# Attention's values product: three bf16 parts of V against two fp16 parts of the probabilities becomes plain fp32, four heads side by side

## The chip, the cores and the metric

The kernel runs on one core of one Trainium2 chip. The metric is device time in microseconds (us), the median of some runs; lower is better. The kernel before takes 2604.44 us (three runs, 2602.36 to 2609.08).

The engines are named as in the profile: PE (TensorE, matmuls; PEld is its weight load), DVE (VectorE), ACT (ScalarE), POOL (GpSimd), and SP, whose queue issues most DMAs. PE's clock is reported as the granted share of 2.4 GHz; its two levels are 1.2 and 2.4 GHz.

## The reference

One "macaron" layer on x of shape (16, 512, 256), all in fp32:

```python
x = x + 0.5 * ffn(layernorm(x))          # 16 experts, top 2, plus 2 shared experts
x = x + attention(layernorm(x))
x = x + 0.5 * ffn(layernorm(x))

def attention(x):                        # 16 heads of 16, B = 16, S = 512
    q, k, v = heads(x @ Wq + bq), heads(x @ Wk + bk), heads(x @ Wv + bv)
    scores = q @ k.T / 4 + bias          # 8 heads look back, 8 look forward: triangular mask
    out = softmax(scores) @ v            # with a slope on the distance (ALiBi)
    return out @ Wf + bf
```

The mask halves the work: of the 4 x 4 tiles of 128 x 128 scores of a head, 10 are computed, so a head's values product covers 4 + 3 + 2 + 1 = 10 tiles, or 1280 columns of 128 keys each.

## The kernel before, in words

The program is written out in full by a planner. `schedule()` lists every piece of work with a due time, a cost, what it needs and what buffers it takes; `Plan.run` plays the five queues against each other and fixes the order in which each engine works through its pieces. The engines then follow that order and wait on semaphores. So an engine that waits for one piece holds back all that stand behind it on that engine.

The span has five stages. First the layer-0 feed-forward of 6 batches with their expert tiles. Then attention, batch after batch (16 of them), each beside other work: the layer-0 feed-forward and tiles of the other 10 batches beside the first 5, only the layer-1 feed-forward of the batch before beside the middle 7, and the layer-1 tiles of 11 batches beside the last 4. Last come the tiles of the last 5 batches and the gathers and stores.

Attention of a batch, before the change, in 8 pairs of heads:

- `qk` and `v` project the normalised x. Their operands are fp32r halves (`token_product`, three products for one). Q and K are split in bf16 parts and written by DMA into `q_stack` and `k_stack`, so that one bf16 product gives a score of full accuracy.
- `row` (L993, mask L997): scores with queries on the partitions. DVE takes each row's maximum (L1378, L1385) and `shift` makes it into two bf16 parts (L1489, L1492). PE transposes these (L1004), ACT copies them (L1184), and a DMA (L779) puts them into two rows of `q_stack`.
- `score` (L1015, mask L1019): the same scores, keys on the partitions, now less the maximum. A pair has 5 units of 512 columns. ACT takes the exponential of each unit twice, once in fp32 (L1170) and once in fp16 (L1173), and POOL subtracts (L1614) to get the fp16 remainder. Two fp32 buffers and four pairs of fp16 buffers hold them (`p`, `ps`).
- `values` (L1039): for each of the unit's four 128 x 128 tiles and each of the two fp16 parts, that tile is the stationary operand and 49 columns stream against it: three bf16 parts of V (16 each) and a column of ones, whose sum is the softmax's denominator. Eight matmuls a unit, 320 a batch.
- `v`, `v rest`, `v last` make the three parts of V on DVE and ACT (L1465, L1154, L1473, L1160, L1479).
- `normalise` (L1504, L1506, L1508): DVE adds the three parts, takes the reciprocal of the denominator and multiplies, into `o_tok`, tokens on the partitions. PE transposes that (L870), ACT and DVE split it, and `project` multiplies by Wf.

The expert tiles, which the prediction reads as samples of plain fp32 matmuls, are L943 (transposes), L953 (128 x 256, twice) and L962 (64 x 256, twice).

## Time and profile before

| | |
|---|---|
| median of three runs | 2604.44 us |
| the profiled execution | 2615.08 us |
| its span, first to last instruction | 2613.2 us |
| PE busy | 1922.0 us (74%) |
| PEld busy | 1445.9 us (55%) |
| DVE busy | 1744.9 us (67%) |
| POOL busy | 1487.3 us (57%) |
| ACT busy | 1337.7 us (51%) |
| mean granted clock of PE | 0.839 |

Busy shares are means over stages with different limits, so the stage table among the rows below is read first. PE's busy time counts the tail of each matmul, in which the next one already runs; the distance from start to start is what a matmul costs the engine.

### The profile page before, as it was taken

What the parts mean: (1) busy time and instruction counts of PE and PEld (TensorE: products, weight loads), DVE (VectorE), ACT (ScalarE), POOL (GpSimd) and SP (SyncE); (2) the same over time, 40 slices, a digit from 0 to 9 for tenths busy, and PEclk for the clock granted to TensorE, in tenths of its full rate; (3) what the DMA queues carried; (4) which work ended last, traced back from release to release, by engine and by line L of the source; (5) the groups of instructions that cost most, each with busy time, mean ns of one, the idle gap of its engine ahead of it and who ended that gap; (6) DMA issues with size and microseconds to landing.
All of it is one profiled execution on the core that took longest, in us unless ns stands there. A gap on an engine that the chain in (4) does not pass through costs nothing.

```text
span 2613.2 us, 46305 instructions
## 1 busy us (share of the span) xinstructions
PE 1922.0 (74%) x15312; PEld 1445.9 (55%) x15312; DVE 1744.9 (67%) x4187; ACT 1337.7 (51%) x2721; POOL 1487.3 (57%) x1351
## 2 busy tenths in 40 slices
PE   4548885577889899956778767767888888863870
PEld 3446664455666666645655556545666666642550
DVE  5344455687876667789889878877776776653333
ACT  2224442264566667645656656656766576641330
POOL 4332225675765554567777677777655556545426
PEclk9778887788899898978878879878898899986775
DMA  6236663622665666424333442354655557428884
GB/s 191 81 131 209 192 197 114 119 52 49 199 170 160 157 156 152 119 52 76 55 67 58 58 81 58 51 89 118 167 146 134 146 114 157 134 90 271 282 258 153
DMA packets 295162, 343.75 MB, mean 132 GB/s; under 512 B 37640, under 2 KB 254472, under 8 KB 294920
## 3 DMA queue, kind: packets, MB, share of 16 engines
q1 hardware_dynamic: 270352, 273.65, 41.3%
q0 software_dynamic: 24576, 67.14, 9.0%
q8 instruction: 127, 2.08, 0.4%
q14 instruction: 107, 0.88, 0.1%
HBM read 164.00 MB, written 130.02 MB: 113 GB/s over the span
## 4 chain that ended last, share of the span: by engine, by line
PE 30%; DVE 25%; POOL 18%; issue 13%; DMA 7%; ACT 4%; SPq 2%; DVEq 0%; POOLq 0%; ACTq 0%
POOL y_tok L1590 7%; POOL sorted_x L1568 6%; PE bank L962 4%; PE bank L953 4%; PE bank L842 4%; PE bank L844 3%; PE bank L843 3%; DVE row_max L1385 3%; DVE x_att L1452 3%; DMA q_stack<-shift_t 2%; PE bank L1015 2%; PE bank L993 2%; PE bank L1039 2%; POOL work L1614 2%; DMA y_tok<-sorted_y,position 2%
## 5 line engine op out<-in xcount | busy, mean ns | idle before, releaser
L1614 POOL TENSOR_TENSOR work<-work 128x512 f16<-128x512 f32 x640 | 744.4, 1177 | 421.0 <-ACT work L1173 413.2
L1170 ACT ACTIVATE work<-bank 128x512 f32<-128x512 f32 x640 | 381.4, 596 | 298.4 <-POOL work L1614 186.4
L1385 DVE TENSOR_REDUCE row_max<-bank 128x1 f32<-128x512 f32 (+2 forms) x768 | 358.2, 504 | 145.8 <-PE bank L997 143.6
L1173 ACT ACTIVATE work<-bank 128x512 f16<-128x512 f32 x640 | 381.9, 597 | 14.9 <-PE bank L1039 14.9
L1015 PE MATMUL bank<-q_stack,k_stack 101*128 101x256 bf16 (+3 forms) x1024 | 290.2, 327 | 70.8 <-DMA q_stack<-shift_t 63.0
L1039 PE MATMUL bank<-v_parts,work 128*128 128x49 bf16 x5120 | 236.9, 191 | 140.2 <-POOL work L1614 83.1
L1039 PEld LDWEIGHTS bank<-v_parts,work 128*128 128x128 f16 x5120 | 200.4, 101 | 211.7 <-issue 159.0
L1568 POOL DMA_INDIRECT sorted_x<-xn,position x256 | 253.1, 989 | 107.2 <-issue 69.9
L993 PE MATMUL bank<-k_stack,q_stack 99*128 99x256 bf16 (+3 forms) x1024 | 298.6, 339 | 16.8 <-DVE row_max L1385 7.7
L1590 POOL DMA_INDIRECT y_tok<-sorted_y,position x216 | 206.9, 958 | 177.1 <-DVE x_ffn L1452 71.5
L962 PE MATMUL bank<-t_w,t_h 64*128 64x256 f32 x752 | 243.6, 450 | 62.4 <-DVE t_h L1439 61.5
L953 PE MATMUL bank<-t_xt,t_w 128*128 128x256 f32 x752 | 239.7, 448 | 9.9 <-DMA t_w<-expert_w 3.8
L997 PE MATMUL bank<-cbf 128*128 128x128 bf16 x1024 | 215.1, 241 | 0.0
L962 PEld LDWEIGHTS bank<-t_w,t_h 64*128 64x128 f32 x752 | 141.9, 209 | 123.9 <-DVE t_h L1439 80.5
L1019 PE MATMUL bank<-cbf 128*128 128x128 bf16 x1024 | 209.3, 235 | 0.0
L1436 DVE SCALAR_TENSOR_TENSOR t_h<-t_th,bank 64x256 f32<-64x256 f32 x188 | 76.8, 408 | 177.8 <-ACT t_th L1124 176.6
L842 PE MATMUL bank<-w_down,hs_buf 128*128 128x256 f32 x256 | 94.8, 370 | 136.7 <-POOL hs_buf L1597 136.4
L1132 ACT ACTIVATE t_y<-bank 128x512 f32<-128x512 f32 x188 | 112.2, 597 | 151.6 <-PE bank L962 150.2
L1015 PEld LDWEIGHTS bank<-q_stack,k_stack 101*128 101x128 bf16 x1024 | 106.9, 104 | 148.8 <-DMA q_stack<-shift_t 72.9
L1597 POOL TENSOR_TENSOR hs_buf<-h_buf,hs_buf 128x512 fp32r<-128x512 f32 x64 | 81.6, 1275 | 173.1 <-ACT hs_buf L1098 172.8
L953 PEld LDWEIGHTS bank<-t_xt,t_w 128*128 128x128 f32 x752 | 148.4, 218 | 55.7 <-issue 32.9
L993 PEld LDWEIGHTS bank<-k_stack,q_stack 99*128 99x128 bf16 x1024 | 110.2, 108 | 87.3 <-issue 37.6
(168 smaller groups left out, 4538.6 us busy)
## 6 DMA issues: line engine op xcount, KB each, us to landing
t_w<-expert_w SPq DMA_DIRECT2D x188, 256.0 KB, 3.1
t_x<-sorted_x SPq DMA_DIRECT2D x188, 256.0 KB, 3.6
sorted_y<-t_y SPq DMA_DIRECT2D x188, 256.0 KB, 3.6
q_stack<-qk_part SPq DMA_DIRECT2D x192, 128.0 KB
k_stack<-qk_part SPq DMA_DIRECT2D x192, 128.0 KB, 6.2
sorted_x<-zeros SPq DMA_DIRECT2D x68, 256.0 KB, 2.4
x_ffn<-in_L_attn_x SPq DMA_DIRECT2D x16, 512.0 KB, 3.7
x_store<-x_ffn SPq DMA_DIRECT2D x16, 512.0 KB, 3.3
```

What stands on the lines that cost most here:

```text
L953: ins = pe.matmul(ps[:, 0:RT], weights[:, P * d:P * d + P], xt[:, d, :], start=(d == 0), stop=(d == ND - 1))
L962: ins = pe.matmul(ps[:, D * t:D * t + D], hidden[:, P * t:P * t + P], weights[0:ME, ND * P:ND * P + D], start=(t == 0), stop=(t == 1), ski ...
L993: pe.matmul(ps[:, col:col + k1 - k0], q_stack[0:ROWS_S, h, P * qt:P * qt + P], k_stack[0:ROWS_S, h, k0:k1], start=(n == 0), stop=False, sk ...
L997: ins = pe.matmul(ps[:, c:c + P], ident_bf, mask, start=False, stop=True, skip_group_check=True)
L1015: pe.matmul(ps[:, col:col + q1 - q0], k_stack[0:ROWS_P, h, P * kt:P * kt + P], q_stack[0:ROWS_P, h, q0:q1], start=(n == 0), stop=False, sk ...
L1039: ins = pe.matmul(ps[:, 64 * g:64 * g + VW], ps_buf[item(*of) % NPS][part][:, c:c + P], v_parts[b % 2][:, kt, h, 0:VW], start=first, stop= ...
L1170: act.activation(p_buf[n % 2], src, ACT.Exp).then_inc(*exp_done.step(*of))
L1173: act.activation(ps_buf[n % NPS][0], src, ACT.Exp).then_inc(*exp_hi.step(*of))
L1385: ins = dve.tensor_reduce(row_max[p % 2][:, n:n + 1], src[:, col:col + q1 - q0], X, ALU.max)
L1568: pool.indirect_dma_start(sorted_x[l, group_of(l, b)], bass.IndirectOffsetOnAxis(ap=position[:, b, k, t:t + 1], axis=0), xn[buffer][:, t, ...
L1590: pool.indirect_dma_start(y[:, k, t, :], None, sorted_y[l, g], bass.IndirectOffsetOnAxis(ap=position[:, b, k, t:t + 1], axis=0)).then_inc( ...
L1614: pool.tensor_tensor(ps_buf[n % NPS][1], p_buf[n % 2], ps_buf[n % NPS][0], ALU.subtract).then_inc(*p_lo.step(*of))
```

## The change

Two heads in five units become four heads in ten units (`GH`, `NG`, `UNITS`), in three sets: units 0 to 3 (one block of 512 columns for each head), 4 to 7 (384 and 128), 8 and 9 (two heads at 256 each). ACT takes one exponential per unit, in fp32, into a buffer for the set (`p_buf`, one for each). POOL's subtraction is gone.

In `values` V is now the stationary operand: 17 columns of V and ones, read as 32, in plain fp32. The probabilities stream against it, up to 512 columns at once. Each of the four heads has its own 32 columns of the array and its own 32 partitions of one bank, in a tile of 128 x 32. There are 16 such matmuls for four heads, 64 for a batch, in the order block by block with the four heads next to each other.

V stays fp32 (one ACT copy out of the bank), and its bias is folded into the output's bias once. The result has heads on the partitions, so no transposes and no split are needed. ACT copies the bank to `o_raw`, a DMA stores it to DRAM (`o put`), two DMAs read it back (`heads`): the values packed, and the denominator of each head spread over its 16 partitions. DVE takes the reciprocal of 128 x 512, POOL multiplies, and `project` is plain fp32 from `o_pack` and `w_o`: 8 matmuls instead of 24.

The tile pipeline's input buffers `t_x` and `t_w` go from 4 to 3 to make room. Due times of the neighbours move by a few units.

```diff
-    plan.size.update(x_ffn=2, x_att=3, y_tail=4, v_parts=2, p=2, ps=NPS, pair=2, t_x=4, t_w=4, t_xt=2, t_h=2,
+    plan.size.update(x_ffn=2, x_att=3, y_tail=4, v=2, p0=1, p1=1, p2=1, pair=2, o_raw=1, t_x=3, t_w=3, t_xt=2, t_h=2,
                      t_y=3)
...
-                part(s, "ACT", 1.2, score, (score, "PE"), takes=[
-                    ("p", ("p", b, p, slot), [(score, "POOL")]), ("ps", ("ps", b, p, slot), [(values, "PE")])])
-                part(s, "POOL", 1.18, score, (score, "ACT"))
...
+                part(s, "ACT", 0.6, score, (score, "PE"), takes=takes)
...
                 elif name == "score":
-                    act.activation(p_buf[n % 2], src, ACT.Exp).then_inc(*exp_done.step(*of))
-                    if before["ps", *of]:
-                        act.wait_ge(*o_full.at(*before["ps", *of][1:]))
-                    act.activation(ps_buf[n % NPS][0], src, ACT.Exp).then_inc(*exp_hi.step(*of))
+                    if u == SETS[c][0] and before["p", b, g, c]:
+                        act.wait_ge(*o_full.at(*before["p", b, g, c][1:]))
+                    act.activation(p_of(u), psum("score", *of)[:, :], ACT.Exp).then_inc(*exp_done.step(*of))
...
                 elif name == "values":
-                        for qt in range(q0 // P, q1 // P):
-                            g, c = 2 * qt + hh, col + P * qt - q0
-                            for part in range(2):
-                                ins = pe.matmul(ps[:, 64 * g:64 * g + VW],
-                                                ps_buf[item(*of) % NPS][part][:, c:c + P],
-                                                v_parts[b % 2][:, kt, h, 0:VW], start=first,
-                                                stop=False, skip_group_check=True)
-                                first = False
+                    for r in ((0,), (1, 3), (2,))[c]:
+                        for hh in range(GH):
+                            kt, u, col, q0, q1 = tile_of(g, hh, r)
+                            v0 = VW * (H * kt + GH * g + hh)
+                            ins = pe.matmul(ps[VR * hh:VR * hh + VR, q0:q1], v_rows[b % 2][:, v0:v0 + VR],
+                                            p_of(u)[:, col:col + q1 - q0], start=(r == 0), stop=(r == 2),
+                                            skip_group_check=True)
...
+                elif name == "heads":
+                    b, m = of
+                    for i in range(2):
+                        sp.wait_ge(*o_put[i].at(b, 2 * m + i))
+                    if b:
+                        sp.wait_ge(*proj_full.at(b - 1, 1))
+                    heads = o_store[b, 2 * m:2 * m + 2].rearrange("g (h r) s -> (g h) r s", r=VR)
+                    sp.dma_start(o_pack[:, m, :], heads[:, 0:HD, :]).then_inc(*o_got[m].step(b, 0))
+                    if before["den", b, m]:
+                        sp.wait_ge(*o_ready.at(*before["den", b, m][1:]))
+                    sp.dma_start(den[:, :], heads[:, HD:VW, :].broadcast_to((HB, HD, S))).then_inc(*o_got[m].step(b, 1))
...
-                elif name == "normalise":
+                elif name == "heads":
+                    b, m = of
+                    dve.wait_ge(*o_got[m].at(b, 1))
+                    dve.reciprocal(den[:, :], den[:, :]).then_inc(*den_done.step(b, m))
...
+                    pool.tensor_tensor(o_pack[:, m, :], o_pack[:, m, :], den[:, :], ALU.mult
+                                       ).then_inc(*o_ready.step(b, m))
```

How the order moves, at three places of the attention stage. First PE, around the values products in the middle of the program. Before, `waits p_lo` is the wait for POOL's remainder, and each unit has a wait and eight matmuls of its own:

```order
L997 MATMUL bank<-cbf 128x128
L1039 MATMUL bank<-v_parts,work 128x49 [waits exp_hi,p_lo]
L1039 MATMUL bank<-v_parts,work 128x49 x7
L1039 MATMUL bank<-v_parts,work 128x49 [waits p_lo,exp_hi]
L1039 MATMUL bank<-v_parts,work 128x49 x7
L1039 MATMUL bank<-v_parts,work 128x49 [waits p_lo,exp_hi]
L1039 MATMUL bank<-v_parts,work 128x49 x7
L1004 MATMUL bank<-cbf,shift 16x128 [waits h_step,shift_step]
```

After, on PE, the second and third set of four heads (L1052 and L1030 are the `score` and `row` products, 32 is the height of the output):

```order
L1052 MATMUL bank<-q_stack,k_stack 128x256 [waits exp_done]
L1056 MATMUL bank<-cbf 128x128
...
L1074 MATMUL bank<-p_buf,v_rows 32x384 [waits exp_done]
L1074 MATMUL bank<-p_buf,v_rows 32x384 x3
L1074 MATMUL bank<-p_buf,v_rows 32x128 x4
L1074 MATMUL bank<-p_buf,v_rows 32x256 [waits exp_done]
L1074 MATMUL bank<-p_buf,v_rows 32x256 x3
L1030 MATMUL bank<-k_stack,q_stack 128x512 [waits exp_done]
L1034 MATMUL bank<-cbf 128x128
```

The wait for POOL is gone; a set waits for ACT's last exponential of it, and then 4 or 8 long matmuls run in one piece.

ACT before, where its two exponentials of a unit wait for POOL (`p_lo`) and for an older values product (`o_full`):

```order
L1170 ACTIVATE work<-bank 128x512 [waits p_lo,score_full]
L1173 ACTIVATE work<-bank 128x512 [waits o_full]
L1184 ACTIVATE shift_t<-bank 16x128 [waits shift_row1,shift_full]
L1145 ACTIVATE qk_part<-rest 128x512 [waits qk_step]
L1140 ACTIVATE qk_part<-bank,bias_qk 128x512 [waits scattered10,qk_full]
L1170 ACTIVATE work<-bank 128x512 [waits p_lo,score_full]
L1173 ACTIVATE work<-bank 128x512 [waits o_full]
```

ACT after, in the same stage (L1207 is the copy of a finished group to `o_raw`):

```order
L1219 ACTIVATE shift_t<-bank 32x128 [waits score_full,shift_row0,shift_full]
L1207 ACTIVATE o_raw<-bank 128x512 [waits o_put0,o_full]
L1135 ACTIVATE hs_buf<-h_buf 128x512 [waits y_full,h_step]
L1200 ACTIVATE p_buf<-bank 128x512 [waits o_full,score_full]
L1200 ACTIVATE p_buf<-bank 128x512 [waits score_full] x3
L1200 ACTIVATE p_buf<-bank 128x512 [waits o_full,score_full]
L1200 ACTIVATE p_buf<-bank 128x512 [waits score_full] x3
```

One exponential for a unit, and a wait for PE's values product (`o_full`) only at the first unit of a set.

SP after, in the stage with layer-1 tiles: the round trip of the heads (L800, L808, L811) stands between the tiles' transfers:

```order
L800 DMA o_store<-o_raw 128x512 [waits o_copied]
L774 DMA sorted_y<-t_y 128x2x256 [waits ty_out]
...
L774 DMA sorted_y<-t_y 128x2x256 [waits ty_out]
L808 DMA o_pack<-o_store 128x1x512 [waits proj_full,o_put1,o_put0]
L811 DMA den<-o_store 128x1x512 [waits o_ready]
L756 TENSOR_LOAD tile_i [waits tx_full]
L757 ISA
L757 DMA t_x<-sorted_x 128x2x256
```

SP waits for the landing of two stores before it reads them back, with the tiles' loads queued behind.

## Rows read from the trace of the kernel before

**Rows 1.** Busy time by stage; windows in us, then us (instructions), clock, DMA

```profile
core 0: us, PE busy (x) PEld busy (x) DVE busy (x) ACT busy (x) POOL busy (x), PEclk, DMA share, GB/s
0.00:527.00 527.00, 333.71 (x1580) 260.30 (x1580) 262.04 (x830) 166.11 (x335) 205.95 (x201) 0.81 0.52 154
527.00:1157.00 630.00, 522.42 (x4478) 390.15 (x4479) 463.59 (x1054) 386.94 (x794) 378.21 (x333) 0.88 0.52 130
1157.00:1862.00 705.00, 523.42 (x5206) 393.80 (x5205) 588.19 (x1243) 420.74 (x850) 509.52 (x453) 0.83 0.40 76
1862.00:2314.00 452.00, 398.79 (x3515) 301.14 (x3515) 315.88 (x736) 300.40 (x622) 258.75 (x227) 0.92 0.52 134
2314.00:2613.00 299.00, 143.67 (x539) 100.51 (x537) 115.21 (x326) 63.46 (x123) 134.87 (x139) 0.68 0.69 222
```

**Rows 2.** Values matmuls alone in the three attention stages: busy us (count)

```profile
527.00:1157.00 630.00, 75.20 (x1600) 0.88 0.52 130
1157.00:1862.00 705.00, 103.41 (x2240) 0.83 0.40 76
1862.00:2314.00 452.00, 57.88 (x1272) 0.92 0.52 134
```

**Rows 3.** Waits in the middle stage, 1157 to 1862: total, times, longest

```profile
ACT work L1170 <- POOL work L1614: 106.3, 62, 9.2
...
PE bank L1039 <- POOL work L1614: 66.3, 44, 4.9
```

**Rows 4.** Page, costliest groups: busy us, mean ns; idle before, releaser

```profile
L1614 POOL TENSOR_TENSOR work<-work 128x512 f16<-128x512 f32 x640 | 744.4, 1177 | 421.0 <-ACT work L1173 413.2
...
L1173 ACT ACTIVATE work<-bank 128x512 f16<-128x512 f32 x640 | 381.9, 597 | 14.9 <-PE bank L1039 14.9
```

**Rows 5.** All groups by line: DVE's part of normalising and splitting V

```profile
L1508 DVE TENSOR_TENSOR o_tok<-o_sum,o_rden 128x128 f32<-128x128 f32 x128 | 72.3, 565 | 4.4
...
L1506 DVE RECIPROCAL o_rden<-bank 128x8 f32<-128x8 f32 x128 | 25.0, 195 | 0.0
...
L1465 DVE TENSOR_TENSOR rest<-bank,bias_v 128x512 f32<-128x512 f32 x32 | 21.6, 679 | 2.2 <-PE bank L844 2.1
...
L1294 DVE RECIPROCAL top<-top 128x4 f32<-128x4 f32 x32 | 5.7, 178 | 1.1
```

**Rows 6.** PE's timeline in the fourth stage: start us, duration us

```profile
2085.00 0.39 PE L993 MATMUL bank<-k_stack,q_stack 99*128 99x512 bf16 x1
2085.23 0.22 PE L997 MATMUL bank<-cbf 128*128 128x128 bf16 x1
2085.29 0.36 PE L1039 MATMUL bank<-v_parts,work 128*128 128x49 bf16 x8
2085.49 1.11 PE L953 MATMUL bank<-t_xt,t_w 128*128 128x256 f32 x4
2086.44 0.38 PE L1015 MATMUL bank<-q_stack,k_stack 101*128 101x512 bf16 x1
2086.66 0.22 PE L1019 MATMUL bank<-cbf 128*128 128x128 bf16 x1
2086.71 0.33 PE L1015 MATMUL bank<-q_stack,k_stack 101*128 101x384 bf16 x1
```

**Rows 7.** Timeline around one shift transpose, L1004, in a tile of 32 columns

```profile
1874.20 0.22 PE L1019 MATMUL bank<-cbf 128*128 128x128 bf16 x1
1874.34 0.09 PEld L1004 LDWEIGHTS bank<-cbf,shift 128*16 128x16 bf16 x1 [0.16 <-issue]
1874.35 0.22 PE L1004 MATMUL bank<-cbf,shift 128*16 128x128 bf16 x1
1874.50 0.10 PEld L1015 LDWEIGHTS bank<-q_stack,k_stack 101*128 101x128 bf16 x1
1874.50 0.39 PE L1015 MATMUL bank<-q_stack,k_stack 101*128 101x512 bf16 x1
```

**Rows 8.** Waits in the last stage, 2340 to 2550

```profile
POOL y_tok L1590 <- DVE x_ffn L1452: 71.5, 9, 9.0
```

**Rows 9.** DMA issues of 256 KB: KB each, median us to landing

```profile
sorted_y<-t_y SPq DMA_DIRECT2D x188, 256.0 KB, 3.6
```

More of the change, by code:

```diff
@@ L22 @@
 NSH = 2
-NPAIR = H // 2
+GH = 4
+NG = H // GH
+UNITS = 10
+SETS = ((0, 4), (4, 8), (8, 10))
 HB = P // HD
@@ L425, in schedule @@
+        for m in range(2):
+            heads = "heads", b, m
+            at = t + 8 * m + 4 + 9.6
+            part(at, "SP", 1.0, heads, (("o put", b, 2 * m), "SP"), (("o put", b, 2 * m + 1), "SP"),
+                 takes=[(f"o_pack{m}", ("o_pack", b, m), [(("project", b, 1), "PE")]),
+                        ("den", ("den", b, m), [(heads, "POOL")])], lag=3.0)
+            part(at + 0.5, "DVE", 0.69, heads, (heads, "SP"))
+            part(at + 0.6, "POOL", 1.2, heads, (heads, "DVE"))
         t = start + 16 * (b - 1)
@@ L428, in schedule @@
         transposes(t + 6.7, "att", 0, b, (("norm", "att", 0, b), "ACT"))
-        part(t + 6.0, "POOL", 2.4, ("bias", b), (("norm", "att", 0, b), "ACT"))
-        for m, at in ((0, 8.3), (1, 14.7)):
+        part(t + 6.0, "POOL", 2.4, ("bias", b), (("norm", "att", 0, b), "ACT"), (("bias",), "DVE"))
+        for m, at in ((0, 9.3), (1, 16.3)):
             for w in range(2):
@@ L444, in schedule @@
-            takes = [bank("fill", v, (v, "DVE")), (f"rest{half}", ("rest", *v), [(last, "DVE")])]
-            if half == 0:
-                takes.append(("v_parts", ("v_parts", b), [(("values", b, NPAIR - 1, 4), "PE")]))
-            part(t + 10.3 + 0.2 * half, "PE", 1.5, v, *split("att", 0, b), (("attention weights",), "DVE"),
-                 takes=takes, lag=0.25)
-            part(t + 10.3 + 0.2 * half, "DVE", 0.69, v, (v, "PE"))
-            part(t + 10.3 + 0.2 * half, "ACT", 0.65, v, (v, "DVE"))
@@ L451, in schedule @@
-            part(t + 10.9 + 0.2 * half, "DVE", 0.69, second, (v, "ACT"))
-            part(t + 10.9 + 0.2 * half, "ACT", 0.65, second, (second, "DVE"))
-            part(t + 11.0 + 0.2 * half, "DVE", 1.1, last, (second, "ACT"))
+            v = "v", b, half
+            takes = [bank("fill", v, (v, "ACT"))]
+            part(t + 11.0 + 0.2 * half, "PE", 1.5, v, *split("att", 0, b), (("attention weights",), "DVE"),
+                 takes=takes, lag=0.25)
+            takes = [("v", ("v", b), [(("values", b, NG - 1, 2), "PE")])] if half == 0 else []
@@ L455, in schedule @@
+            part(t + 11.0 + 0.2 * half, "ACT", 0.65, v, (v, "PE"), takes=takes)
         t = start + 16 * (b + 1)
-        transposes(t + 4.3, "o", 0, b, (("normalise", b, NPAIR - 1), "DVE"))
         for half in range(2):
             project = "project", b, half
-            part(t + 5.3 + 0.1 * half, "PE", 1.5, project, *split("o", 0, b),
+            part(t + 6.9 + 0.1 * half, "PE", 1.9, project, *[(("heads", b, m), "POOL") for m in range(2)],
                  takes=[bank("fill", ("proj", b, half), (project, "DVE"))], lag=0.25)
-            part(t + 5.3 + 0.1 * half, "DVE", 0.69, project, (project, "PE"), (("bias", b), "POOL"))
@@ L462, in schedule @@
-        moments_and_norm(t + 6.15, "ffn", 1, b, (("project", b, 1), "DVE"))
-        transposes(t + 7.65, "ffn", 1, b, (("norm", "ffn", 1, b), "ACT"))
-        routing((t + 8.7, t + 9.3, t + 10.65, t + 11.25), 1, b)
-        shared((t + 9.7, t + 11.3, t + 10.7, t + 12.3, t + 13.3, t + 13.7, t + 14.3), 1, b)
+            part(t + 6.9 + 0.1 * half, "DVE", 0.69, project, (project, "PE"), (("bias", b), "POOL"))
+        moments_and_norm(t + 7.6, "ffn", 1, b, (("project", b, 1), "DVE"))
+        transposes(t + 9.1, "ffn", 1, b, (("norm", "ffn", 1, b), "ACT"))
@@ L1047, in do @@
                     if half == 0:
-                        act_ready("o", 0, b)
+                        for m in range(2):
+                            pe.wait_ge(*o_ready.at(b, m))
                     ps = take(("proj", *of), x_new, "att", *of)
-                    token_product(ps, half, act_t[act_buffer("o", 0, b)], 3).then_inc(*proj_full.step(*of))
+                    for i in range(2):
+                        t = 2 * half + i
+                        for m in range(ND):
+                            ins = pe.matmul(ps[:, D * i:D * i + D], o_pack[:, m, P * t:P * t + P], w_o[:, m, :],
+                                            start=(i == 0 and m == 0), stop=(m == ND - 1), skip_group_check=True)
+                    ins.then_inc(*proj_full.step(*of))
             pe.wait_ge(const_in, 32)
```

400 lines of the change are left out of this document (189 added, 211 removed).

## The prediction

> **What bounds the kernel now.** I read the busy time by stage first, then the waits of the middle stage, then PE's timeline for prices. The table by stage [rows 1] shows attention from 527 to 2314 us in three stages. A batch makes 320 values matmuls, so the counts 1600, 2240 and 1272 (some records are missing) are 5, 7 and 4 batches [rows 2]. PE is busy 83%, 74% and 88% of the three stages; next comes DVE with 74%, 83% and 70%. So the first and last attention stages, which carry expert tiles, are near PE's limit. The middle one is not: DVE is the busiest there, and PE stands idle for 182 of 705 us. The waits say with whom: ACT's first exponential waits 106.3 us for POOL's subtraction, and PE's values matmuls wait 66.3 us for it [rows 3]. POOL spends 1177 ns on each of 640 subtractions, ACT 597 ns on each second exponential [rows 4]. In the last stage PE is busy 144 of 299 us, and the wait that fills it is the gathers' (71.5 us) [rows 8]; the change does not reach there.
>
> **What is removed off PE.** POOL loses 744.4 us, 46.5 a batch, and gets two multiplies back. ACT loses 381.9 us, 24 a batch, and more with V's parts [rows 4]. On DVE six groups go, the first L1508 with 72.3 us, the last L1465 with 21.6, together 249.7 us or 15.6 a batch [rows 5]. With the split of the transposed output and half of the shift pairs, less the new reciprocals, I count 17 a batch. A reciprocal of 128 x 512 has no row. At 8 elements it takes 195 ns and at 4 it takes 178 [rows 5]; so it lies between the 679 ns of the plain 128 x 512 in the same rows and about 0.2 + 508 x 17/4 ns = 2.3 us. I take 1.4 us, 2.8 a batch; DVE has room for either end. The Trainium skill (VectorE: DVE Perf Modes, "First, the fixed hardware budget") says that a reciprocal repeats an iterative divide 8 times; at its 0.96 GHz that would make an estimated 4.3 us for each, 6 us a batch more on DVE than I count. No row shows that length.
>
> All this is worth only what PE can use of it, so PE decides.
>
> **What is added on PE.** Prices are at the clock of the fourth stage, 0.92 [rows 1].
> - A column of one pass: the bf16 matmul of 512 columns starts 0.23 us before its mask, 0.45 ns a column. Two plain fp32 matmuls of 256 columns (four records: each matmul is run as two) take 0.95 us from start to start, 1.86 ns a column, so plain fp32 is four passes, two in each record [rows 6].
> - Old values: an item of 8 takes 0.20 us from start to start [rows 6], 40 items a batch, 8.0 us.
> - New values: 16 heads x 1280 columns x 4 passes x 0.45 ns = 36.9 us a batch if the four heads' matmuls do not overlap, a quarter, 9.2, if all four run at once. No row shows column tiles side by side, so these are the two ends. Between them lies what the order suggests: a head's two records need the same 32 columns of the array, so the second waits for the first. If PE starts its matmuls strictly in order, the next head can only start with the second record, and never more than two run at once: 18.4 us, and one lone record at each set's ends (0.46, 0.23 and 0.23 us by their columns, four groups) 3.7, together 22.1. I take this. The Trainium skill (TensorE: Matmul & The Clock Gate, Part 3) says that matmuls start and end strictly in order, which makes the 22.1; it also reports tiles of different columns starting about 4 ns apart, and three column tiles 2.38 times as fast, which makes something near the 9.2 if the two records of a head do not hold the queue. The trace before has neither case.
> - Change of tile shape: the mask matmul of 128 columns ahead of the 32-column transpose lasts 0.15 us to the next start instead of 0.05, and the transpose as well; the weight load does not run ahead [rows 6, 7]. That is 0.10 each way, 0.2 a set, 12 sets a batch, 2.4 us.
> - Gone: eight fp32 transposes of 128 columns, at about half of a 256-column record's 0.24 us, 1.0; four of the eight shift transposes at 0.25, 1.0 [rows 6, 7]. `project` goes from 24 one-pass matmuls to 8 of four passes, 16 records x 0.24 = 3.8 us; the old ones lie between 24 x 0.12 and 24 x 0.24 = 2.8 and 5.8. I take even.
>
> Sum on PE for a batch: 22.1 + 2.4 - 8.0 - 1.0 - 1.0 = +14.5 us with pairs. With four at once 9.2 + 2.4 - 10.0 = +1.6; with none 36.9 + 2.4 - 10.0 = +29.3.
>
> **From work to time.** PE's busy time falls with a better clock: in the middle stage 0.83 was granted, in the fourth, where PE is dense, 0.92 [rows 1]. With dense work throughout, 522, 523 and 399 us become 500, 472 and 399. Adding 5, 7 and 4 times 14.5: 572, 574, 457. To these comes PE's idle share. Before it was 17%, 26% and 12%; 12% went with DVE at 70% and ACT at 66% [rows 1]. Afterwards DVE has 463.6 - 85 = 379, 588.2 - 119 = 469 and 315.9 - 68 = 248 us, ACT and POOL less than half of the stages. I take 8%, 9% (DVE still fills three quarters of the middle) and 8%: 622, 631 and 497 us, that is -8, -74 and +45, in all -37. The DRAM round trip stays on the last batch's path once: two transfers near 3.6 us [rows 9], the reciprocal and a multiply in place of 3 to 4 us of DVE, transposes and split, +8. Three tile buffers instead of four: PE takes over 2.5 us for a tile, a transfer lands in 3.6 [rows 6, 9]; 0 to 15, taken +4. So -25 us of the profiled execution's 2615.08, 2590. That execution lies 10.6 above the median of 2604.44, so I forecast 2580.
>
> Where the gain goes: 46 us of POOL and 41 of ACT and DVE a batch are bought with 14.5 of PE, the engine that was already first in 9 of 16 batches.
>
> **Rivals.**
> - *Four at once.* For it: the four heads stand next to each other and have their own columns and partitions. Against: two records for each head in one queue. PE's work becomes 508, 483, 405. The middle is then DVE's, 469 us at 85% busy, 552; the others at 9% idle 558 and 445. Sum -232, +12 for the ends: 2384 by the median.
> - *None at once (the slower side).* The place is the values matmul itself. All four heads stream against all 128 rows, and nothing in the rows shows two matmuls in the array beyond the tail of one under the head of the next. The work becomes 646, 677, 516; at 6% idle 688, 720, 549: +58, +15, +97, with the ends +182: 2786. The change breaks even where a batch costs some 13 to 15 us more on PE, that is at an overlap of about 1.7 to 1.8.
> - *Pairs, but with PE held by the new round trip and the coarse sets.* Each set has one fp32 buffer, so ACT's next set waits for a values product, and SP waits 32 times for stores to land with the shift rows and tile loads behind it. A full 3.6 us of PE each time [rows 9] is 115 us; some of it in the idle share already, +90: 2670. It decides if PE's wait for the shift rows grows with the batch. Against it: SP's queue is far from full, and the planner puts other pieces in between.
>
> **How the numbers follow.** Pairs 0.46, four 0.26, none 0.22, held 0.06. The likeliest gives 2580; with PE's idle share between 5% and 14% its own range is 2500 to 2680. The whole range, 2390 to 2780, cuts half of the four-at-once case below and half of the none case above. Faster or slower counts from 0.3%, 8 us, about what a measurement can tell. Within pairs, under 2597 (idle below about 9.5%) I give 0.58, no change 0.09, slower 0.33. Four at once is faster nearly always, the other two hardly ever. Together 0.53 faster, 0.05 the same, 0.42 slower.
>
> **What would show it.** The starts of the sixteen values matmuls settle the main step. With pairs, the eight records of a 512-column set take 5 x 0.46 = 2.3 us, two by two; with four at once about 1.0, with none 3.7. Next: weight load and start after a set 0.1 us late on each side; POOL busy down by some 690 us and ACT by some 400; PE's clock in the middle stage up from 0.83; the middle stage shorter than 705 us, the fourth longer than 452. A reciprocal over 2.3 us, or waits on `o_pack` or on the shift rows that grow with the batches, would show a step wrong. The forecast falls with the overlap: if that is not near two, the time is one of the rivals'.

## The result, and the profile after

The changed kernel takes 2538.48 us in the median of ten runs (2526.6 to 2542.7), against 2609.99 us of the kernel before in the same comparison (2599.83 to 2634.12): a ratio of 0.9713, with a 95% interval of 0.9683 to 0.9744. The profiled execution took 2538.44 us, its span 2536.6 us. So it is 2.9% faster. The forecast was 2580 us, 1% faster than the median of 2604.44 shown ahead of it: the time fell as forecast, but by three times as much.

The busy times on the page after, for what answers to the table of before:

```profile
PE 1859.5 (73%) x11924; PEld 1291.2 (51%) x11924; DVE 1389.0 (55%) x3579; ACT 1023.9 (40%) x2015; POOL 781.7 (31%) x743
```

POOL lost 705.6 us (the forecast said some 690), ACT 313.8 (some 400), DVE 355.9 (17 x 16 = 272), and PE only 62.5. DVE lost more than counted although the new reciprocals cost more than was taken, because instructions that the change left alone became shorter. One of them, before and after (L1277 and L1308 are the same line of the program):

```profile
L1277 DVE TENSOR_TENSOR rt<-rt,top 128x64 f32<-128x64 f32 x32 | 14.1, 441 | 1.1
```

```profile
L1308 DVE TENSOR_TENSOR rt<-rt,top 128x64 f32<-128x64 f32 x32 | 7.2, 225 | 1.1
```

In the trace of before, 21 of these 32 ran while POOL did nothing and took 224 to 226 ns each; the nine that ran beside POOL's subtraction (L1614) took 828 to 1220 ns. The row maxima of 512 columns, which DVE reads from a bank, took 683 ns with and without POOL. So POOL's subtractions also held up part of DVE's work, and the forecast had no term for that.

The stages of the changed kernel, in the columns of [rows 1], say where the time went:

```profile
0.00:531.00 531.00, 338.63 (x1612) 265.85 (x1613) 263.51 (x833) 168.56 (x338) 205.10 (x202) 0.81 0.52 153
531.00:1127.00 596.00, 493.37 (x3391) 336.71 (x3394) 343.79 (x842) 285.80 (x564) 149.26 (x136) 0.90 0.59 155
1127.00:1756.00 629.00, 484.98 (x3756) 319.55 (x3752) 405.95 (x991) 278.62 (x542) 204.48 (x188) 0.88 0.47 103
1756.00:2238.00 482.00, 396.16 (x2667) 267.75 (x2659) 264.85 (x612) 229.57 (x454) 93.03 (x84) 0.90 0.57 151
2238.00:2536.00 298.00, 146.41 (x508) 101.36 (x508) 110.93 (x304) 61.37 (x118) 129.86 (x134) 0.65 0.69 219
```

The first and the last stage have hardly moved (527 to 531 us, 299 to 298). The three attention stages went from 630, 705 and 452 us to 596, 629 and 482: the two long ones gained 34 and 76 us, the fourth, in which PE was densest, took 30 us longer. And PE's idle share in them is 17%, 23% and 18% (102.6, 144.0 and 85.8 us), where it was 17%, 26% and 12%: PE works less, but the idle time hardly shrank.

What PE waits for in the attention stages (500 to 2300 us; total us, times, longest):

```profile
PE bank L1052 <- DMA q_stack<-shift_t: 119.6, 19, 12.5
PE bank L1087 <- POOL o_pack L1620: 64.8, 13, 15.1
PE bank L1041 <- DVE shift L1507: 49.9, 15, 9.8
PE bank L990 <- DVE t_h L1471: 39.3, 9, 8.8
```

And the kernel before, over its whole span:

```profile
PE bank L1039 <- POOL work L1614: 83.1, 58, 4.9
PE bank L1015 <- DMA q_stack<-shift_t: 63.0, 28, 6.8
PE bank L1004 <- DVE shift L1492: 58.2, 32, 4.0
```

The wait for POOL's subtraction is gone. In its place stand longer waits for the shift rows (63.0 to 119.6 us) and a new one of the projection for the heads that came back from DRAM (64.8 us). They are few and long: 12.5 and 15.1 us at the longest, where none of the three waits of before took over 6.8.

The values matmuls, which decided the forecast, are four at once. PE's timeline in the fourth stage, a set of 512 columns:

```profile
2131.23 0.22 PE L1056 MATMUL bank<-cbf 128*128 128x128 bf16 x1
2131.38 1.06 PE L1074 MATMUL bank<-p_buf,v_rows 128*32 128x512 f32 x8
2132.37 1.13 PE L990 MATMUL bank<-t_w,t_h 64*128 64x256 f32 x4
```

Eight records take 0.99 us from start to start. Their single starts, from the same trace, us (duration ns):

```
head 0..3, first record    2131.375 (617)  2131.382 (617)  2131.388 (617)  2131.395 (617)
head 0..3, second record   2131.828 (592)  2131.835 (592)  2131.842 (592)  2131.848 (592)
next instruction (L990)    2132.371
```

In the program each head's fp32 matmul is one instruction, followed by the next head's. The four first records start 7 ns apart; each head's second record starts 0.45 us later. (The trace does not name a record's head; that four records 7 ns apart belong to four heads follows from the runs below, where the records of one column tile start 0.44 us apart.) So a head that waits for its columns does not hold the three behind it.

The new reciprocal, which had no row before, and the multiply behind it:

```profile
L1513 DVE RECIPROCAL den<-den 128x512 f32<-128x512 f32 x32 | 107.3, 3353 | 138.7 <-DMA den<-o_store 138.7
L1620 POOL TENSOR_TENSOR o_pack<-o_pack,den 128x512 f32<-128x512 f32 x32 | 40.5, 1267 | 460.6 <-DVE den L1513 460.6
```

A reciprocal takes 3.35 us, above the upper bound of 2.3 us in the forecast. And DVE stands idle for another 138.7 us ahead of them: its order puts the reciprocal where the denominators have not come back yet, and other pieces, row maxima among them, queue behind.

### The profile page after: what moved, and what is told of

Same layout as the page of the kernel before. It is cut to its first block and busy times, and to the rows that moved or that the text cites. A ratio compares the mean times of both kernels' runs of the same rounds, so it can differ in the third digit from the quotient of the medians.

```text
span 2536.6 us, 36249 instructions
## 1 busy us (share of the span) xinstructions
PE 1859.5 (73%) x11924; PEld 1291.2 (51%) x11924; DVE 1389.0 (55%) x3579; ACT 1023.9 (40%) x2015; POOL 781.7 (31%) x743
## 5 line engine op out<-in xcount | busy, mean ns | idle before, releaser
L1200 ACT ACTIVATE p_buf<-bank 128x512 f32<-128x512 f32 x640 | 365.3, 597 | 342.6 <-PE bank L1056 337.9
L1052 PE MATMUL bank<-q_stack,k_stack 101*128 101x512 bf16 (+3 forms) x1024 | 278.4, 322 | 129.3 <-DMA q_stack<-shift_t 119.6
L1030 PE MATMUL bank<-k_stack,q_stack 99*128 99x512 bf16 (+3 forms) x1024 | 274.8, 320 | 11.9 <-DVE row_max L1417 6.5
L981 PE MATMUL bank<-t_xt,t_w 128*128 128x256 f32 x752 | 231.6, 435 | 17.5 <-DMA t_w<-expert_w 17.0
L1052 PEld LDWEIGHTS bank<-q_stack,k_stack 101*128 101x128 bf16 x1024 | 104.9, 102 | 226.4 <-DMA q_stack<-shift_t 125.6
L1034 PE MATMUL bank<-cbf 128*128 128x128 bf16 x1024 | 203.4, 230 | 0.0
L1056 PE MATMUL bank<-cbf 128*128 128x128 bf16 x1024 | 200.5, 229 | 0.0
L1074 PE MATMUL bank<-p_buf,v_rows 128*32 128x512 f32 (+3 forms) x2048 | 182.0, 452 | 4.3 <-ACT p_buf L1200 4.1
L1600 POOL TENSOR_TENSOR hs_buf<-h_buf,hs_buf 128x512 fp32r<-128x512 f32 x64 | 81.5, 1274 | 332.4 <-ACT hs_buf L1135 331.8
L1513 DVE RECIPROCAL den<-den 128x512 f32<-128x512 f32 x32 | 107.3, 3353 | 138.7 <-DMA den<-o_store 138.7
L1620 POOL TENSOR_TENSOR o_pack<-o_pack,den 128x512 f32<-128x512 f32 x32 | 40.5, 1267 | 460.6 <-DVE den L1513 460.6
L981 PEld LDWEIGHTS bank<-t_xt,t_w 128*128 128x128 f32 x752 | 143.0, 211 | 65.1 <-issue 26.2
L1030 PEld LDWEIGHTS bank<-k_stack,q_stack 99*128 99x128 bf16 x1024 | 105.8, 103 | 117.7 <-issue 65.8
L1614 POOL TENSOR_TENSOR qk_part<-rest,qk_part 128x512 bf16<-128x512 f32 x64 | 74.7, 1174 | 237.8 <-ACT qk_part L1182 237.7
```

The costliest lines, as they stand in the source:

```text
L981: ins = pe.matmul(ps[:, 0:RT], weights[:, P * d:P * d + P], xt[:, d, :], start=(d == 0), stop=(d == ND - 1))
L1030: pe.matmul(ps[:, col:col + k1 - k0], q_stack[0:ROWS_S, h, P * qt:P * qt + P], k_stack[0:ROWS_S, h, k0:k1], start=(n == 0), stop=False, sk ...
L1034: ins = pe.matmul(ps[:, c:c + P], ident_bf, mask, start=False, stop=True, skip_group_check=True)
L1052: pe.matmul(ps[:, col:col + q1 - q0], k_stack[0:ROWS_P, h, P * kt:P * kt + P], q_stack[0:ROWS_P, h, q0:q1], start=(n == 0), stop=False, sk ...
L1056: ins = pe.matmul(ps[:, i:i + P], ident_bf, mask, start=False, stop=True, skip_group_check=True)
L1074: ins = pe.matmul(ps[VR * hh:VR * hh + VR, q0:q1], v_rows[b % 2][:, v0:v0 + VR], p_of(u)[:, col:col + q1 - q0], start=(r == 0), stop=(r == 2),
```

## The experiments

Three questions: how many heads run at once and what that is worth; where the idle time comes from; and what the small terms (buffers, reciprocal) cost. "Work" is PE's busy time and "idle" the rest, both from the first values matmul to the first PE record after the last one; for the kernel before 527 to 2315 us and for the changed one 531 to 2241. Ratios are to the kernel before, timed in the same comparison on the same chip. The kernels were timed in five such comparisons, in which the kernel before had medians of 2609 to 2614 us, so a few us between two rows of the table mean nothing.

| kernel | median us | ratio (95%) | work | idle |
|---|---|---|---|---|
| before | 2610 | 1 | 1445 | 343 |
| the change | 2538.48 | 0.9713 (0.9683-0.9744) | 1375 | 336 |
| four heads in one column tile | 2870.88 | 1.0965 (1.0893-1.1037) | 1765 | 275 |
| in two column tiles | 2728.87 | 1.0418 (1.035-1.0487) | 1515 | 387 |
| head by head | 2551.07 | 0.973 (0.9664-0.9796) | 1396 | 327 |
| shift row ahead of scatter | 2493.49 | 0.9524 (0.9463-0.9585) | 1390 | 284 |
| plan: true reciprocal | 2520.08 | 0.9647 (0.9582-0.9712) | 1410 | 288 |
| plan: true trip | 2473.64 | 0.9465 (0.94-0.9529) | 1377 | 281 |
| plan: both | 2434.05 | 0.9314 (0.9286-0.9343) | 1367 | 244 |
| both, shift row ahead | 2442.07 | 0.9352 (0.9329-0.9376) | 1390 | 240 |
| no reciprocal, old plan | 2454.49 | 0.9391 (0.9358-0.9424) | 1365 | 264 |
| no reciprocal, true plan | 2426.09 | 0.9289 (0.9224-0.9354) | 1368 | 242 |
| true plan, ACT issues shift rows | 2379.80 | 0.9109 (0.9047-0.9172) | 1351 | 199 |
| change, ACT issues shift rows | 2554.40 | 0.9796 (0.9722-0.987) | 1396 | 331 |
| before, ACT issues shift rows | 2596.38 | 0.9947 (0.9915-0.9979) | 1434 | 334 |
| before, three tile buffers | 2623.93 | 1.0069 (1.0036-1.0102) | 1438 | 347 |

**How many heads at once.** One column tile for all four heads, two for two and two:

```
-  ins = pe.matmul(ps[VR * hh:VR * hh + VR, q0:q1], ...
+  ins = pe.matmul(ps[0:VR, q0:q1], ...                              # one
+  ins = pe.matmul(ps[VR * (hh % 2):VR * (hh % 2) + VR, q0:q1], ...  # two
```

Heads that share a tile overwrite each other, and the denominators are read back from the first tile alone (an edit of that DMA that the cut above leaves out), so both kernels give a time and no result.

> All four heads' values products go to the same 32 columns of the array and the same 32 partitions of the bank (only the last head's values survive there, and the denominator is read from there too), so they cannot run side by side; everything else as in the changed kernel. Theory Q (each column tile has its own turn, the four run at once; that is where the change's PE time went): a batch's values products cost 36.9 us instead of 9.2 at full clock, +27.7 us of PE work a batch, 443 in all. PE stood idle for about 20 us a batch before, of which the longer work can take up some: 2780 to 2960 us. The values matmuls of 512 columns start 0.43 to 0.46 us apart. Rival S (the overlap is not real, only the records of a tile look alike, and the values were never the bound): within 1% of the changed kernel, 2510 to 2570.

> Heads 0 and 2 share one column tile, 1 and 3 another; heads 2 and 3 overwrite 0 and 1, the denominator is read from the first tile alone. Theory Q: two at once, 18.4 us a batch, +9.2 of PE work, 147 us in all; what the idle time takes up of it is the question, so 2580 to 2690. This is PE's load in the forecast's likeliest case, so its time shows how well the step from PE's work to the kernel's time was sized, apart from the overlap: that step gave 2580. Rival S: no difference from the changed kernel.

PE's timeline of a 512-column set, in one column tile:

```profile
2293.17 3.62 PE L1074 MATMUL bank<-p_buf,v_rows 128*32 128x512 f32 x8
2296.72 1.13 PE L990 MATMUL bank<-t_w,t_h 64*128 64x256 f32 x4
```

and in two:

```profile
2250.71 1.91 PE L1074 MATMUL bank<-p_buf,v_rows 128*32 128x512 f32 x8
2252.55 0.34 PE L1030 MATMUL bank<-k_stack,q_stack 99*128 99x384 bf16 x1
```

From start to start 3.55, 1.84 and, in the change, 0.99 us: the time goes with the records that each column tile has to run, eight, four, two. The forecast had 3.7, 2.3 and 1.0 for none, pairs and four. The kernel with two tiles stands for the forecast's likeliest case: PE's work in it, 1515 us, is even under the 1603 that the forecast had. It takes 2729 us, not 2580, and also more than the 2580 to 2690 expected of this run: it is slower than before. Its idle time says why:

```profile
PE bank L1052 <- DMA q_stack<-shift_t: 120.6, 20, 13.0
PE bank L1087 <- POOL o_pack L1620: 99.3, 13, 20.2
PE bank L990 <- DVE t_h L1471: 53.6, 7, 11.6
```

So the forecast held two errors of opposite sign: it took too much work for PE and too little idle time. A batch's values matmuls take 10.6 us from start to start in the change, 19.3 with two tiles and 36.3 with one. As an estimate, the line through the times of the first two crosses the time of before at about 13.9 us, an overlap of 36.9/13.9 = 2.7; the forecast had put the break-even at 1.7 to 1.8.

**Is it strict order with luck, or an own turn for each column tile?** The two matmuls of each head put next to each other, so that four records of one tile stand in a row:

```
-  for r in ((0,), (1, 3), (2,))[c]:
-      for hh in range(GH):
+  for hh in range(GH):
+      for r in ((0,), (1, 3), (2,))[c]:
           ... # the blocks of 512 and 256 columns as two halves
```

> The same products and result, but head by head: in each set a head's blocks come in a row, and the blocks of 512 and 256 columns in halves, so that four records (two matmuls of two) of one column tile stand together before the next head's. Theory Q (a column tile waits only for itself, and the engine looks far enough ahead): all four heads still start within some 0.03 us, a 512-column set takes about 1.0 us, the kernel stays within 1%: 2515 to 2565. Theory N (the engine lets a record pass only its nearest neighbour, or starts strictly in order): a set takes 13/16 of the serial time, about 3 us for 512 columns, +20 us a batch, 2750 to 2850.

(Against what was expected of it, its result is not that of the changed kernel, so it gives a time only.) The timeline of one set, cut off at 2129.20 us and then at 2129.40 us:

```profile
2129.11 0.44 PE L1076 MATMUL bank<-p_buf,v_rows 128*32 128x256 f32 x4
```

```profile
2129.11 0.66 PE L1076 MATMUL bank<-p_buf,v_rows 128*32 128x256 f32 x8
```

Within 0.09 us four records have started, and within 0.29 us eight. They start at 2129.112, .126, .139, .152, then .352, .367, .379, .393. In the kernel with one tile its records start 0.44 us apart (512 columns) and not 14 ns, so these are one and then two of each head, though the program has head 0's four records first. All 16 take 1.03 us to the next start, where strict order would want about 3 us (16 x 0.22 less the three places at which two heads meet). So records of other column tiles pass a waiting one: head 3's first starts ahead of nine that stand before it. That is shown; with it falls the premise of the forecast.

**Where the idle time comes from: SyncE's queue.** The view that led there is SyncE's timeline in the middle stage of the changed kernel:

```profile
1464.47 3.85 SPq L822 DMA_DIRECT2D q_stack<-qk_part  x6
1468.42 3.85 SPq L822 DMA_DIRECT2D k_stack<-qk_part  x6
1472.32 0.59 SPq L800 DMA_DIRECT2D o_store<-o_raw  x1
1472.96 0.68 SPq L795 DMA_DIRECT2D q_stack<-shift_t  x1
```

and PE's in the same stretch:

```profile
1468.48 0.23 PE L1041 MATMUL bank<-cbf,shift 128*32 128x128 bf16 x1 [1.49 <-DVE shift L1507]
1482.60 0.61 PE L1052 MATMUL bank<-q_stack,k_stack 101*128 101x512 bf16 x1 [12.48 <-DMA q_stack<-shift_t]
```

The shift row's transpose is done at 1468.7 us, and ACT's copy of it 0.3 us later. Its DMA is issued at 1472.96, behind twelve scatters and a store of 256 KB, and PE goes on at 1482.6: 8 KB take nearly ten microseconds behind them. The remedy within the queue is to let the second half of the scatter wait for the shift row:

```
+  if m == 1:
+      used = used + [(("shift out", b, 0), "SP")]
```

> One need more in the plan: the second half of the Q and K scatter (12 DMAs on SP) of the next batch may only be issued after that batch's first shift row. Theory H (head of line: PE's 12 us wait in each middle batch is for a shift row that is queued behind 7.7 us of scatter issues and their 1.5 MB): the 12.4 us waits go to under 4, -8 us for each of some 7 batches in the middle stage and little elsewhere, 2470 to 2500. Rival L (a latency chain through the batch sets the pace and the wait only moves: the scatter, now late, holds the second half of the heads): no gain, 2520 to 2560, with a new PE wait for the scattered rows.

2493.49 us, 45 less than the change, and idle 336 to 284 us. The time is the expected one, but the wait went only a third of the way: PE's wait for shift rows fell from 119.6 to 82.8 us, and its longest is 9.5 us and not under 4.

**Where the idle time comes from: the plan.** The order of all work comes from a planner that is told costs and delays. The change told it 0.69 us for the reciprocal (3.35 measured), and 2.6 and 3.0 us for the two halves of the trip through DRAM. Numbers near those of the trace instead, called the true ones below (a store of `o_raw` lands in 4.6 us in the median, but between 2 and 9):

```
-  part(at + 9.1, "SP", 0.5, put, (put, "ACT"), lag=2.6)
+  part(at + 9.1, "SP", 0.5, put, (put, "ACT"), lag=5.0)
   part(at, "SP", 1.0, heads, ...
-       ("den", ("den", b, m), [(heads, "POOL")])], lag=3.0)
-  part(at + 0.5, "DVE", 0.69, heads, (heads, "SP"))
+       ("den", ("den", b, m), [(heads, "POOL")])], lag=6.0)
+  part(at + 0.5, "DVE", 3.4, heads, (heads, "SP"))
```

> The changed kernel, its order of work planned with the times that the trace of the changed kernel shows for the way through DRAM: heads' copy seen 5.0 us after it was issued (2.6 planned), heads read back 6.0 us (3.0 planned), reciprocal 3.4 us (0.69 planned). Theory P (the idle time of TensorE, 336 of 1710 us in the attention stage, is there because the planner ordered the work for a shorter trip): the 65 us in which TensorE waited for the multiplied heads ahead of the projection fall to under 25, and the time by 20 to 50 us, to 2490 to 2520. Rival W (the wait only moves: what stands later in order makes shift rows later): the idle time stays at 320 to 350 us with other releasers, and the time within 15 us of the changed kernel's 2538.

> The two edits together: shift rows issued ahead of the scatter of queries and keys (which alone gave 2493 us, idle 284 us), and the planner told the true times of the way through DRAM. If the two waits are apart, the gains add: idle 240 to 265 us, time 2450 to 2475. If both removed the same slack (a later wait takes what either gives), the time is that of the first edit alone, 2485 to 2500; if the plan's longer trip pushes the projection and the shared layer past the next batch's work, over 2500.

2434.05 us: 104 less than the change, twice the most that was expected, with not one instruction added or taken away. The waits of this kernel:

```profile
PE bank L1052 <- DMA q_stack<-shift_t: 93.8, 27, 13.9
PE bank L1087 <- POOL o_pack L1620: 16.6, 3, 15.2
PE bank L1041 <- DVE shift L1507: 9.3, 6, 3.5
DVE den L1513 <- DMA den<-o_store: 41.5, 14, 8.4
```

The projection's wait fell from 64.8 to 16.6 us, and DVE's wait for the denominators from 138.7 to 41.5. An engine runs in order, so while DVE stands before a reciprocal whose input is still in DRAM, the pieces behind it, and with them the next shift row, stand too: PE's wait for DVE's `shift` fell from 49.9 to 9.3 us. I read this as the larger loss; the waits fit it, but no run took it apart. Not all of the gain stayed: between the first and the last values product PE's wait for POOL's `hs_buf` (L1600) rose from 8.2 to 41.7 us. And new numbers reorder everything; plans that are wrong in the other direction were not tried, so how much any new order would give is open. The two edits together gave 2442.07 us, below all that was expected, but nothing beyond the plan alone (the intervals of the ratios overlap). PE's wait for the shift rows is 88.1 us there, against 93.8, so under the new plan the second edit hardly brought them earlier.

Which of the planned numbers was it? Each alone:

> The changed kernel, its plan told one true time only: the reciprocal at 3.4 us of VectorE where 0.69 was planned (the trip through DRAM planned as before). With both true times the plan gave 2434 us, 104 less than the changed kernel. If VectorE's overload is what the plan did not see (32 times 2.7 us, 87 us of VectorE), this alone gives most of it: 2450 to 2480. If the trip's delay is what it did not see, it gives under 30 us: 2510 to 2540.

> The counterpart: the plan told the true delays of the way through DRAM (5.0 and 6.0 us instead of 2.6 and 3.0), the reciprocal still planned at 0.69 us. If the delay is the cause, most of the 104 us come: 2440 to 2480, and TensorE's 65 us of waiting for the multiplied heads fall under 30. If VectorE's time is the cause: 2510 to 2540.

The reciprocal's time alone gave 18 us (its ratio's interval overlaps that of the change), the trip's delay alone 65, both 104. With the first alone DVE still waits, with the second it does not:

```profile
DVE den L1513 <- DMA den<-o_store: 165.6, 29, 10.0
```

```profile
DVE den L1513 <- DMA den<-o_store: 40.3, 14, 4.8
```

Both times lie where the theory of the delay put them, though TensorE's wait for the multiplied heads fell only to 50.2 us in the second, and not under 30. So the delay is the larger part, and some 20 us come only when both are true.

**The reciprocal's price.** A copy of the same tile in its place, so that the division is left out, first in the changed kernel, then in the one with the true plan:

```
-  dve.reciprocal(den[:, :], den[:, :])
+  dve.tensor_copy(den[:, :], den[:, :])
```

> The changed kernel with a copy of the same 128x512 fp32 tile in the place of its reciprocal on VectorE: the division is left out, so this is only a price. 32 reciprocals of 3.35 us go, copies of 0.3 to 0.7 us come: 85 to 98 us of VectorE. Theory Q (the reciprocal stands in the way to the projection and holds row maxima queued behind it, so that it is part of what TensorE waits for): the time falls by 25 to 60 us, to 2480 to 2515, and TensorE's wait for the multiplied heads falls from 65 to under 40 us. Rival S (VectorE, 55% busy, has room and the wait is the trip's): under 12 us, 2526 to 2540.

> The kernel planned with all true times (2434 us), with a copy in the place of the reciprocal: the division is left out, a price only. In the changed kernel the same edit gave 84 us. If the reciprocal costs through its place in an order that did not reckon with it, the true plan has already taken most of it back, and this gives 0 to 25 us more: 2410 to 2434. If VectorE's 3.35 us are themselves on the path that sets the end, it gives 50 to 90 again: 2345 to 2385.

The copies take 14.2 us together, so 93 us of DVE are gone in both. In the changed kernel that gave 84 us, more than I expected of either theory, although DVE's wait for the denominators stayed at 138.7 us; in the well-planned one it gave 8, within its uncertainty. The same 93 us of work cost nearly all or nearly nothing, by where they stand in the order.

**Does the queue's loss belong to the change?** Shift rows issued by ScalarE, right behind the copy that makes them:

```
-  sp.wait_ge(*shift_out.at(b, p))
-  sp.dma_start(q_stack[ROWS_S:ROWS_P, ...], shift_t[p % 2][:, :])
+  act.wait_ge(*shift_out.at(b, p))
+  act.dma_start(q_stack[ROWS_S:ROWS_P, ...], shift_t[p % 2][:, :])
```

> The kernel planned with all true times, the 64 shift rows issued by ScalarE right behind the copy that makes them, not by SyncE, where six-part scatters of 3.8 us each stand ahead of them. TensorE still waits 92 us for shift rows there. If the queue's order is the cause of it, the wait falls under 60 us and the time by 15 to 40: 2395 to 2420. If the transfer itself is the cause (some 2 us each, and the copy's own time), or the 64 issues hold ScalarE's exponentials (0.7 us each, 45 us in all), the time stays or rises: 2430 to 2460.

> The changed kernel as it was planned, with its 64 shift rows issued by ScalarE. Moved ahead of the scatter within SyncE's queue they gave 45 us; under the true plan their issue by ScalarE gave 54. If the queue's order and the plan are two separate losses, this gives 45 to 60: 2480 to 2495. If only a right plan lets the earlier rows count, under 30: over 2508.

> The kernel before, with its 128 shift rows issued by ScalarE right behind the copy instead of by SyncE, and nothing else. TensorE waits 63 us there for shift rows (120 in the changed kernel). If the rows that come late through SyncE's queue are a loss that the change made, this gives under 20 us here: 2590 to 2615, or makes it slower by the 128 issues of 0.66 us (85 us) that ScalarE then carries, with two exponentials to each score: up to 2660. If it is a loss common to both kernels it gives 25 to 50: 2560 to 2585.

With the true plan (the first of the three) this gave 2379.80 us, 54 less again, and the best of all kernels here: 8.9% under the kernel before. That is more than the 15 to 40 that were expected. PE's wait for shift rows there:

```profile
PE bank L1050 <- DMA q_stack<-shift_t: 35.9, 20, 6.0
```

In the kernel before, the same edit gave 0.5% (14 us), as expected of a loss that the change made, and PE's wait for the shift rows hardly fell from its 63.0 us:

```profile
PE bank L1013 <- DMA q_stack<-shift_t: 57.2, 23, 6.9
```

So little of that wait came from SyncE's queue there, though the 128 issues that ACT carries in that kernel may hide a part of the gain. And in the changed kernel with its old plan it gave nothing: 2554.40 us, 16 above the change's median, with ratios whose intervals just overlap. Of the two theories on this run the second comes true, only further than it said. The waits of this last one:

```profile
PE bank L1085 <- POOL o_pack L1621: 84.9, 13, 14.3
PE bank L1050 <- DMA q_stack<-shift_t: 47.3, 14, 5.8
DVE den L1514 <- DMA den<-o_store: 183.2, 31, 9.9
```

PE's wait for the shift rows fell from 119.6 to 47.3 us, as meant. But DVE's wait for the denominators rose from 138.7 to 183.2 and the projection's from 64.8 to 84.9, so that the idle time stayed at 331 us. The rows were early, and then the heads' trip was late. That the trip itself got longer because its store now stands behind the scatters is my reading, and was not tried apart. Nor is it settled why the edit within SyncE's queue gained 45 us where this one gained none; in that kernel DVE waited 130.3 us for the denominators.

**Three buffers for the tiles.** The kernel before with `t_x=3, t_w=3`:

> The kernel before with three buffers instead of four for the gathered tokens and weights of the expert tiles, the one part of the change that only costs. The forecast took 4 us for it. Theory: the two expert stages move by 0 to 10 us (the last stage took 298 us before and after the change). Rival: 15 us or more, and the change would then have given that much more without it.

2623.93 us, 0.7% slower (0.4 to 1.0%, 9 to 26 us), nearer the rival's 15 us than the expected 0 to 10. PE's waits for the weights of a tile, with four buffers and with three:

```profile
PE bank L953 <- DMA t_w<-expert_w: 3.8, 2, 3.3
```

```profile
PE bank L953 <- DMA t_w<-expert_w: 18.7, 8, 4.5
```

They grew by 14.9 us. The two profiled spans (2613.2 and 2614.9 us) differ by less than 2 us, so the size of the loss rests on the ratio. The price was taken at 4 us, with 15 as the upper end, and is nearer to that end or over it.

## Why the forecast was right and where it was wrong

- **PE's order, wrong.** The step "If PE starts its matmuls strictly in order, the next head can only start with the second record" fell: the values matmuls take 10.6 us a batch from start to start, not 22.1; the case with four at once had 9.2, with the later start behind a set priced apart. The Trainium skill (TensorE: Matmul & The Clock Gate, Part 3) says that matmuls start and end strictly in order; this trace does not agree, with second records 0.45 us behind and another tile's first record 7 ns behind. Its other statement, that tiles of different columns start about 4 ns apart, is near the 7 ns measured, and was the better guide. My error was to give the reading that combined both only 0.26.
- **PE's work, right once that is mended.** The stages of the rival with four at once were 508, 483 and 405 us; measured are 493, 485 and 396.
- **The idle share, wrong.** The 8%, 9% and 8% that were taken became 17%, 23% and 18%. The reasoning was that PE's idle time would go with the load of POOL, ACT and DVE. POOL's load fell as said, DVE's middle stage even to 406 us and not 469. But PE's idle time did not follow them: much of it was long waits in the orders of DVE and SyncE, for a trip whose delay was planned too short. A better plan took 92 of the 336 us away, and the shift rows through ScalarE another 44; what the other 199 us are made of is open. The rival "held by the new round trip" described this and got 0.06, with a phrase against it ("the planner puts other pieces in between") that holds only for a planner with true numbers. Those numbers stood in the diff (2.6, 3.0, 0.69) beside rows of 3.6 us for one transfer [rows 9], and comparing them would have shown it.
- **The reciprocal, wrong.** 1.4 us was taken, with 2.3 as the upper end; it is 3.35. The bound came from the slope of 17 ns over four elements between two shapes [rows 5], 4.3 ns an element; from 8 to 512 elements it is (3353 - 195)/504 = 6.3 ns. The estimate of 4.3 us, worked out from the repeat count of 8 in the Trainium skill (VectorE: DVE Perf Modes, "First, the fixed hardware budget"), is too high by a quarter; the measured time lies between the two, about as far from either. "DVE has room for either end" was wrong too: 93 us less on DVE gave 84 us.
- **Break-even, wrong.** 1.7 to 1.8 was forecast, about 2.7 is the estimate from the runs, because of the idle share. The 13 to 15 us a batch behind it do not fit the forecast's own sum either, in which 14.5 us still leave a gain of 25: its terms break even at some 16 us a batch, an overlap of about 1.6.
- **ACT and DVE, missed in size.** ACT fell by 314 us and not some 400: 64 copies of the bank to `o_raw` (37.9 us) and those of V were left out. DVE fell by 84 us more than counted, as shown above.
- **Right:** where PE works and where not (the middle stage's length came out at 629 us against 631, but by two errors that cancel), the last stage untouched, a better clock in the middle stage (0.83 to 0.88, though the sum took 0.92), POOL's load, and the fourth stage longer. The slower cases exist: one column tile gives 2871 us where 2786 was forecast, and two give 2729.
- **Luck:** the sign. It was given as faster on the ground of two at once, and the kernel with two at once is 4% slower than before. That four run at once, which the forecast did not take, made up for the idle time that it did not see.

In all, the attention stages moved by -80 us and not by -37. PE's work was forecast at 572 + 574 + 457 = 1603 us and is 1374, 229 too much; its idle time was forecast at 1750 - 1603 = 147 us and is 333, 186 too little. The difference of the two errors is the 43 us. The rival with four at once, 2384 us, had PE's work about right and 159 us of idle time. The best kernel here, with 199 us of it, comes to 2380, with other terms.

## What to carry to other kernels

When a change lengthens a dependence (a trip through DRAM, a slower operation), compare the costs and delays in the plan with the rows of the trace before anything else: here truer numbers for two delays and one duration gave 104 us, more than the change itself. Relief for engines that are not the bottleneck shows in the time only as far as an in-order engine's longest waits get shorter, so read the longest waits and what stands behind them, not the busy shares. And an edit that removes one wait is to be judged by the sum of idle time, since another wait often takes its place.

## What the runs showed of the hardware

Matmuls with stationary tiles of 32 columns in four different places of the array run side by side, each tile taking its own next record, past nine waiting ones of other tiles in the head-by-head kernel: 0.99 us for eight fp32 records of 512 columns against 3.55 us in one tile. A reciprocal of 128x512 fp32 on DVE takes 3353 ns, five times the 679 ns of an addition of that shape [rows 5]. A row of 8 KB that is issued behind 1.5 MB of scatters and a store of 256 KB on the same queue is there for PE ten microseconds after its issue. A DVE instruction with two operands in SBUF (128x64, L1277) takes 225 ns with POOL idle and 828 to 1220 beside POOL's subtractions, while a row maximum read from a bank takes 683 ns either way.
